# A three-stage tail of a network on one core: VectorE, ScalarE and GpSimd share out the interference arithmetic anew

### Which function is being tuned?

```python
attn_r = out_r @ Wo_r.T + bo_r
attn_i = out_i @ Wo_i.T + bo_i
R = jnp.einsum('bnd,ned->bne', attn_r, int_Wr) - jnp.einsum('bnd,ned->bne', attn_i, int_Wi)
I = jnp.einsum('bnd,ned->bne', attn_r, int_Wi) + jnp.einsum('bnd,ned->bne', attn_i, int_Wr)
Ri, Ii = (R[:, :, None, :], I[:, :, None, :])
Rj, Ij = (R[:, None, :, :], I[:, None, :, :])
phase = jnp.arctan2(Ii * Rj - Ri * Ij, Ri * Rj + Ii * Ij)
f = jnp.cos(phase) * strength[..., None]
sup_r = jnp.einsum('bijd,bjd->bd', f, R)
sup_i = jnp.einsum('bijd,bjd->bd', f, I)
```

### Which lines change?

In the output projection ScalarE writes the rounded part of each result and VectorE the low part, and both are stored: `attn` in device memory takes twice the bytes. The weights' staging place is now that of the first operand tile. In the interference stage `attn` comes already split in four chunks of 1 MB, and TensorE takes them chunk by chunk (state by state around the change of weights and in the last unit). GpSimd only sets constants there and issues the loads of the second half's weights. Its additions, the low parts of those weights and of two measurement matrices go to VectorE. ScalarE makes the 12 weighted terms of each unit, with the constants of the Newton step folded into the scale. VectorE works at the cosines of unit u between the magnitudes and the unit vectors of unit u+1. The results are held in one place instead of two. Apart from that, one measurement matrix is copied in device memory ahead of its load, and the semaphores of the encoders are cleared at the start of attention.

```diff
-        attn_sb = sb("attn_sb", [P, 2 * DK, NB])
-        wo_stage = attn_sb[:].rearrange("p (c k) x -> p c k x", c=2)
+        attn_sb = sb("attn_sb", [P, SLOTS, 2, KH, NB], F32R)
+        wo_stage = o_stage
...
-                if not first:
+                if first:
+                    sp.wait_ge(wo_split, c + 1)
+                else:
                     sp.wait_ge(o_split, 2 * (tile - 1) + c + 1)
...
+            def low_attn(tile, c):
+                for et in range(DK):
+                    hi, lo = (attn_sb[:, et // KH, part, et % KH, :] for part in range(2))
+                    dve.wait_ge(attn_rounded, FILLS * tile + DK * c + et + 1)
+                    dve.scalar_tensor_tensor(lo, banks[:, DK * c + et, :], wo_bias[:, c, et:et + 1],
+                                             hi.bitcast(F32), ALU.add, ALU.subtract) \
+                        .then_inc(bank_read, 1)
...
                 split(wo_stage[:, c, :, :], [w[:, c, :, :] for w in wts], wo_rounded, wo_split, c + 1)
+            for c in range(2):
                 split_o(0, c)
-            with dve.Fori(1, ROW_TILES) as tile:
+            dve.wait_ge(bias_loaded, 16)
+            with dve.Fori(0, ROW_TILES - 1) as tile:
                 for c in range(2):
-                    split_o(tile, c)
+                    low_attn(tile, c)
+                    split_o(tile + 1, c)
+            for c in range(2):
+                low_attn(ROW_TILES - 1, c)
...
+                for kh in range(2):
+                    act.wait_ge(attn_stored[kh], 16 * (2 * tile + c + 1))
+                    for et in range(KH * kh, KH * (kh + 1)):
+                        x = DK * c + et
+                        act.wait_ge(bank_full, FILLS * (tile + 1) + x + 1)
+                        act.activation(attn_sb[:, kh, 0, et % KH, :], banks[:, x, :], ACT.Identity,
+                                       bias=wo_bias[:, c, et:et + 1]).then_inc(attn_rounded, 1)
+                    act.wait_ge(attn_rounded, FILLS * tile + DK * c + KH * (kh + 1))
+                    act.wait_ge(bank_read, FILLS * (tile + 1) + DK * c + KH * (kh + 1))
+                    act.dma_start(scr["attn"][tile, c, kh],
+                                  attn_sb[:, kh, :, :, :].rearrange("p a k x -> p (a k x)").bitcast(F32)) \
+                        .then_inc(attn_stored[kh], 16)
 
...
+            def load_a(u, tile, first=False):
+                for x in range(CHUNKS):
                     if not first:
...
+                        if x < CHUNKS - 1:
+                            sp.wait_ge(chunk_used, (CHUNKS - 1) * (u - 1) + x + 1)
+                        else:
+                            sp.wait_ge(part_done, N * u)
+                    sp.dma_start(a_flat[:, x * DK * D:(x + 1) * DK * D], scr["attn"][tile, x // 2, x % 2]) \
+                        .then_inc(a_loaded[x], 16)
...
-            def low_a(unit_no, c):
-                for kh in range(2):
-                    hi, lo = (x[:, c, KH * kh:KH * (kh + 1), :] for x in a)
-                    pool.wait_ge(a_rounded, 4 * unit_no + 2 * c + kh + 1)
-                    pool.tensor_tensor(lo, a_stage[:, kh, :, :], hi.bitcast(F32), ALU.subtract) \
-                        .then_inc(a_split, 1)
...
-            def add_squares(unit_no):
...
-            def pair_zeros(unit_no):
...
+            for n in range(N):
+                for kh in range(2):
+                    int_w.load(pool, t["int_w"], 1, n, kh)
...
+            def by_chunk(u, j):
+                pe.wait_ge(ri_out, 2 * u + 2)
+                for x in range(CHUNKS):
+                    pe.wait_ge(a_loaded[x], 16 * (u + 1))
                     for n in range(N):
...
+                        last = chunk_of_state(u, j, x, n)
+                        if x == CHUNKS - 1:
+                            last.then_inc(part_done, 1)
+                        elif n == N - 1:
+                            last.then_inc(chunk_used, 1)
+            def by_state(u, j, half_begins=False):
+                pe.wait_ge(ri_out, 2 * u + 2)
+                for n in range(N):
+                    for x in range(CHUNKS):
+                        if n == 0:
+                            pe.wait_ge(a_loaded[x], 16 * (u + 1))
+                        if half_begins and x < 2:
+                            pe.wait_ge(int_w.split[x], N + n + 1)
+                        last = chunk_of_state(u, j, x, n)
+                        if x == CHUNKS - 1:
+                            last.then_inc(part_done, 1)
...
+                for j in range(2):
+                    by_chunk(2 * i + j, j)
+            by_chunk(TURN - 1, 0)
+            by_state(TURN, 1)
+            by_state(TURN + 1, 0, half_begins=True)
+            by_chunk(TURN + 2, 1)
+            with pe.Fori(TURN // 2 + 2, LAST // 2) as i:
+                for j in range(2):
+                    by_chunk(2 * i + j, j)
+            by_chunk(LAST - 1, 0)
+            by_state(LAST, 1)
...
-            def round_a(unit_no, c):
-                act.wait_ge(part_done, PARTS_DONE * unit_no + N * (c + 1))
-                for kh in range(2):
-                    act.wait_ge(a_loaded[kh], 16 * (2 * unit_no + c + 1))
...
+            def read(u, tile, j):
+                act.wait_ge(terms_done, u + 1)
+                flat = strength[:, bass.ds(tile, 1), :, :].rearrange("p t i j -> p (t i j)")
+                act.activation(s_raw[:, j, :, :].rearrange("p i j -> p (i j)"), flat, ACT.Copy)
+                act.activation(s_scaled[:, j, :, :].rearrange("p i j -> p (i j)"), flat, ACT.Copy,
+                               scale=1.0 / COS_SCALE).then_inc(s_ready, 1)
                 for pair in range(2):
                     states = slice(2 * pair, 2 * pair + 2)
...
+                    act.wait_ge(part_done, N * u + 2 * (pair + 1))
+                    if pair == 0:
+                        act.wait_ge(weighted_done, u + 1)
+                        act.wait_ge(inverse_done, u + 1)
...
+            def mark_zeros(u):
+                act.wait_ge(t_done, u + 1)
+                act.wait_ge(zeros_done, u + 1)
+                act.activation(zero[:].rearrange("p n e -> p (n e)"), newton, ACT.Relu,
+                               scale=-2.0 * COS_SCALE, bias=unity[:]).then_inc(zero_done, 1)
+            def weigh_pairs(u, j):
+                others = [[i for i in range(N) if i != m] for m in range(N)]
+                act.wait_ge(s_ready, u + 1)
+                act.wait_ge(cos_ready, u + 1)
+                for o in range(N - 1):
+                    for m in range(N):
+                        i = others[m][o]
+                        pair = cos[:, PAIRS.index((min(i, m), max(i, m))), :]
+                        s_im = s_scaled[:, j, i, m:m + 1]
+                        if o == 0:
+                            last = act.activation(terms[:, o, m, :], pair, ACT.Identity, scale=s_im,
+                                                  bias=s_raw[:, j, m, m:m + 1])
+                        else:
+                            last = act.activation(terms[:, o, m, :], pair, ACT.Copy, scale=s_im)
+                last.then_inc(terms_done, 1)
+            def iteration(u, next_tile, j):
+                read(u + 1, next_tile, 1 - j)
+                roots(u + 1)
+                weigh_pairs(u, j)
+                mark_zeros(u + 1)
...
+            def magnitudes(u):
+                dve.wait_ge(ri_out, 2 * u + 6)
+                dve.wait_ge(unit_done, u + 1)
+                dve.tensor_tensor(mag2[:], sq[:, :, 0, :], sq[:, :, 1, :], ALU.add) \
+                    .then_inc(mag2_done, 1)
+            def unit_vectors(u, j):
+                dve.wait_ge(newton_done, u + 1)
                 dve.tensor_tensor(newton, newton, mag2_flat, ALU.mult).then_inc(t_done, 1)
...
+                dve.scalar_tensor_tensor(mag2_flat, newton, 3.0, root, ALU.subtract, ALU.mult) \
+                    .then_inc(inverse_done, 1)
+                dve.wait_ge(inverse_done, u + 2)
+                dve.wait_ge(prods_done, u + 1)
+                dve.tensor_tensor(unit[:], ri[:, j, :, :, :], by_part(mag2[:]), ALU.mult) \
+                    .then_inc(unit_done, 1)
...
+            def cosines(u):
+                dve.wait_ge(unit_done, u + 2)
+                dve.wait_ge(sup_done, u + 1)
+                at = 0
                 for i in range(N - 1):
                     n = N - 1 - i
...
+                    last = dve.tensor_tensor(
                         prod[:, at:at + n, :, :], unit[:, i + 1:N, :, :],
...
+                        unit[:, i, :, :].unsqueeze(1).broadcast_to([P, n, 2, EH]), ALU.mult)
                     at += n
...
+                last.then_inc(prods_done, 1)
+                dve.wait_ge(zero_done, u + 2)
+                at = 0
+                for i in range(N - 1):
+                    n = N - 1 - i
+                    last = dve.tensor_tensor(zeros[:, at:at + n, :], zero[:, i + 1:N, :],
```

(207 more changed lines are left out.)

223 lines of the change are left out of this document (71 added, 152 removed).

### What does the profiler show before the change?

How to read it: one execution, slowest core, us unless ns; L and a number is a source line. 1 busy time by engine, 2 the same in 40 slices (tenths; PEclk the granted TensorE clock), 3 DMA queues, 4 the chain that set the end, 5 groups by cost and what they waited for, 6 DMA issues and landing times. The chain is left out here.

```text
span 3283.2 us, 35299 instructions
## 1 busy us (share of the span) xinstructions
PE 2975.1 (91%) x13136; PEld 2439.9 (74%) x13136; DVE 1403.7 (43%) x1133; ACT 951.9 (29%) x1188; POOL 1307.9 (40%) x766
## 2 busy tenths in 40 slices
PE   8999999999999999996999999997997765777397
PEld 6888887888888888885888888886886653565275
DVE  4333365433221030002333333333333997999725
ACT  2000011101121020002555565554323333333323
POOL 5555556555445454445100000000305676776300
PEclk9999999999999999998999999998999886888698
DMA  5222235323454252224011111102863222222100
GB/s 177 74 73 73 68 121 176 115 73 126 148 173 147 74 170 74 73 73 142 21 32 51 51 51 51 51 26 74 239 173 103 70 65 94 66 80 80 64 20 32
DMA packets 157266, 299.17 MB, mean 91 GB/s; under 512 B 14369, under 2 KB 51233, under 8 KB 155810
## 3 DMA queue, kind: packets, MB, share of 16 engines
q1 hardware_dynamic: 132194, 225.07, 22.8%
q10 hardware_dynamic: 22848, 69.21, 5.4%
q0 software_dynamic: 2176, 4.26, 0.5%
HBM read 208.32 MB, written 90.18 MB: 91 GB/s over the span
## 5 line engine op out<-in xcount | busy, mean ns | idle before, releaser
L217 PE MATMUL ps<-mov_hi,w_hi 128*128 128x512 f32 x2176 | 674.7, 391 | 19.1 <-DVE mov_lo L351 11.9
L217 PE MATMUL ps<-mov_hi,w_lo 128*128 128x512 f32 x2176 | 672.0, 390 | 0.0
L217 PE MATMUL ps<-mov_lo,w_hi 128*128 128x512 f32 x2176 | 671.7, 390 | 0.0
L193 POOL TENSOR_TENSOR w_hi<-w_stage,zeros 128x512 fp32r<-128x512 f32 x272 | 383.2, 1409 | 665.8 <-PE ps L217 507.6
L217 PEld LDWEIGHTS ps<-mov_hi,w_hi 128*128 128x128 f32 x2176 | 409.1, 188 | 109.2 <-issue 12.3
L217 PEld LDWEIGHTS ps<-mov_hi,w_lo 128*128 128x128 f32 x2176 | 409.7, 188 | 85.3
L217 PEld LDWEIGHTS ps<-mov_lo,w_hi 128*128 128x128 f32 x2176 | 409.5, 188 | 85.3
L196 POOL TENSOR_TENSOR w_lo<-w_stage,w_hi 128x512 fp32r<-128x512 f32 x272 | 425.0, 1562 | 21.3
L267 ACT ACTIVATE out_sb<-ps,bias_cols 128x1024 f32<-128x1024 f32 x68 | 76.0, 1118 | 1088.9 <-PE ps L217 1088.9
L1323 PE MATMUL ri_banks<-int_hi,a_hi 128*128 128x512 f32 x512 | 223.3, 436 | 158.1 <-POOL a_lo L1241 124.4
L882 POOL DMA_DIRECT2D int_stage<-in_int_w x8 | 5.9, 739 | 728.0 <-DVE o_lo L994 726.2
(11 more groups left out here) (231 smaller groups left out, 4856.6 us busy)
## 6 DMA issues: line engine op xcount, KB each, us to landing
w_stage<-in_w_enc SPq DMA_DIRECT2D x272, 256.0 KB, 2.9
u_scratch<-out_sb ACTq DMA_DIRECT2D x68, 512.0 KB, 2.6
a_stage<-attn_scratch SPq DMA_DIRECT2D x64, 512.0 KB, 3.6
load_sb<-u_scratch SPq DMA_DIRECT2D x32, 512.0 KB, 5.1
h_scratch<-load_sb ACTq DMA_DIRECT2D x32, 512.0 KB, 4.9
load_sb<-h_scratch SPq DMA_DIRECT2D x32, 512.0 KB, 4.6
o_scratch<-o_sb SPq DMA_DIRECT2D x64, 256.0 KB, 2.0
o_stage<-o_scratch SPq DMA_DIRECT2D x32, 512.0 KB, 6.5
```

The source lines that it names most:

```text
L193: pool.tensor_tensor(w[0][:, q, :], w_stage[:, q, :], zeros[:], ALU.add) \
L217: last = pe.matmul(ps[:, j, half * HALF:(half + 1) * HALF], w[wp][:, q, kk * P:(kk + 1) * P], mov[mp][:, k, half * HALF:(half + 1) * HALF] ...
```

### How fast was the old version?

| | before |
|---|---|
| median of 3 runs | 3283.33 us |
| span of the profiled execution | 3283.2 us |
| TensorE (matmul) busy | 2975.1 us, 91% |
| VectorE busy | 1403.7 us, 43% |
| ScalarE busy | 951.9 us, 29% |
| GpSimd busy | 1307.9 us, 40% |
| moved by DMA | 299.17 MB, mean 91 GB/s |
| first matmul of the interference stage starts | 2486.6 us |
| its last matmul on `attn` starts | 3034.4 us |
| its last transposition of an early tile starts | 3094.3 us |

### What was predicted before the run?

VectorE, slowed by GpSimd beside it, was taken to bound the interference stage. Minus 148 us there, plus 6 and 7 us in the projection, summed to minus 135: 3148 us, 8 times in 10 between 3112 and 3190.

### Faster or slower?

The edit saved 4.2% of the run time.

| | before | after |
|---|---|---|
| median | 3283.41 us (3283.21 to 3284.37, 4 runs) | 3146.2 us (3144.68 to 3148.03, 4 runs) |
| ratio | | 0.9581, 95% interval 0.9567 to 0.9594 |
| span of the profiled execution | 3283.2 us | 3145.1 us |
| VectorE busy | 1403.7 us | 1263.7 us |
| GpSimd busy | 1307.9 us | 904.3 us |

The span lost 138.1 us: the interference stage went from 607.7 to 467.5 us (-140.2), its start moved by +4.2 us, and the time behind it went from 188.9 to 186.8 us (-2.1).

The account below looks back on a forecast made before the run.

Parts of the forecast that it names:

- The price of the clean instructions: Interference stage, GpSimd silent: VectorE operations cost about 1.03 ns a column plus 0.17 us, so new work is 21.8 us a unit.
- hide ScalarE's weighing: Interference stage: the 12 weighing operations, estimated 5 us, move to ScalarE and hide behind 4.7 us of VectorE's unit vectors.
- first matmul of the projection, weights split first: Output projection: its first tile is loaded only after its weights are split, adding 6 us.
- projection, doubled stores: Output projection: doubled stores push the DMA share just over full while the weights load, adding 7 us.
- until VectorE's first full round: Start of the interference stage: 45 us pass before VectorE's first full round.
- 15 rounds: Steady interference stage: 15 rounds of 22.5 us each, gaps included, against about 34 us a unit before.
- splits of the second half's weights, with idle time: Interference stage, change of weights: 15.3 us of splits on VectorE plus about 20 us idle while weights pass one by one.
- splits of the measurement matrices: Interference stage: splitting the matrices, now on VectorE, takes 6.6 us.
- end, to the last transposition: End of the interference stage: 16 us of early tiles up to the last transpose.
- whole stage: Interference stage, first matmul to last transpose: about 460 us where it was 608, a gain of 148 us.
- two engines with nearly equal work: Steady interference stage: VectorE needs 22.5 us a unit with gaps, TensorE's 96 matmuls 21.9 us, so nearly the same period.
- The way to slower that was named: Both stages: attention traffic of 4.2 MB a unit starves TensorE, units stay at 34 us, projection grows 40 us: 3320 us; slower 0.03.

### Why was the prediction right?

**The main cause: VectorE no longer shares with GpSimd's arithmetic.** In the kernel before, VectorE was 99% busy through the interference stage, with 34.2 us of instructions for each of the 16 units and a period of 34.1 us. In the kernel after it has 21.8 us and a period of 24.1. Taking only GpSimd's arithmetic out of the kernel before (all but 8 columns of each place, VectorE's instructions untouched) brought it from 34.2 to 22.3 us and the whole kernel from 3283.08 to 3105.08 us. Adding to the kernel after 14 additions of 512 columns per unit on GpSimd, for which nothing waits, took it from 3146.2 to 3281.03 us, as slow as the kernel before; GpSimd was then busy for about as long as in that kernel (61.66 of 80 us against 59.77). The two together show it from both sides. All of the 12.4 us by which VectorE's work per unit shrank are contention, and its new list of work is by itself no shorter than the old. The 22.3 us without the arithmetic still hold about 1.1 us of loss beside the 8 columns (the 512-column product took 969 ns there and 684 in the kernel after, and six other groups were longer too), which puts the old list at about 21.3 us undisturbed, an estimate from these groups, against 21.8 us for the new. That the kernel without the arithmetic is faster than the real one is no contradiction: there nobody does GpSimd's share. The change gives the sum of squares and the pair marks to VectorE (3.3 us a unit: groups of 19.6 and 32.8 us over 16 units), adds two sums of terms, takes the weighing of the pairs' cosines off it (5.2 us, groups of 26.0 and 56.5 us over 16 units, with GpSimd's arithmetic cut) and makes the low parts of `attn` already in the projection.

The Trainium skill (SBUF — State Buffer, "Who interferes with whom") says that VectorE and GpSimd share one pair of ports as an exclusive lock that is held for a whole instruction, and that a VectorE instruction with two SBUF inputs contends with a GpSimd instruction that reads SBUF. The traces agree: beside 512-column additions on GpSimd the VectorE instructions lose 0.7 to 0.85 us each whatever their length, and those additions take 1902 ns at the median where the shortest took 1037. No run here tells the ports from something else that the two engines might share.

**The price of the clean instructions was right.** The prediction priced all new VectorE work by the lines that ran while GpSimd was idle (2292, 1218 and 692 ns for 2048, 1024 and 512 columns) and got 21.8 us a unit. Measured: 21.8.

**The order carries a second part.** The prediction let 4.7 us of the next unit's vectors hide ScalarE's weighing, estimated at 5 us; it takes 5.4 us (groups of 33.3 and 52.7 us over 16 units), and VectorE still waits 0.7 us for it in each round. With the unrolling undone (VectorE finishes unit u before it takes up unit u+1) and all else kept, the kernel took 3216.3 us: waits of 5.41 us for the terms and 2.31 us for the roots appeared and the period went from 24.1 to 29.35 us. So 70 us of the 137 hang on the unrolling too, but only in a kernel that has given the weighing to ScalarE; the order of the kernel before left VectorE no gap to fill.

**The sum of 3148 us against 3146.2 us is closer than its terms were, and that closeness is luck.** They stood as follows.

| term | predicted | measured |
|---|---|---|
| first matmul of the projection, weights split first | +6 us | +6.2 us (2296.9 to 2303.1) |
| projection, doubled stores | +7 us | 0 (176.3 us in both) |
| until VectorE's first full round | 45 us | 49.4 us (2490.8 to 2540.2) |
| 15 rounds | 337.5 us (22.5 each) | 357 us (23.8 each) |
| splits of the second half's weights, with idle time | 35.3 us | 27 us |
| splits of the measurement matrices | 6.6 us | 6.6 us |
| last unit | 20 us | 20.9 us |
| end, to the last transposition | 16 us | 6.5 us |
| whole stage | 460 us | 467.5 us |
| between projection and stage, and behind the stage | not in the sum | -2.0 us (13.4 to 11.4) and -2.1 us (188.9 to 186.8) |

The steady round is the term that was mis-sized most: 22.5 us were put down with 0.7 us for gaps, and it takes 24.1. The 1.6 us too little are a wait of 1.8 to 1.9 us in each round for the squares. ScalarE copies the matmuls' results of unit u+1 into one of two places (what the change holds in one place instead of two is the superposition's output), which VectorE frees only when it has weighted the results of unit u-1, late in its superposition; ScalarE stood 3.7 us a round in front of it (44.1 us in 12 waits), and it squares each pair behind its copy; VectorE's next round begins with the sum of those squares. With the squares made first, ahead of that wait, the period fell to 22.3 us and the kernel to 3126.72 us. The prediction read the loop as two engines with nearly equal work and did not follow the chain through the place.

The stores did not cost what their DMA share suggested. The share in the projection's first stretch rose from 0.86 to 0.98 and the rate from 232 to 311 GB/s. ScalarE did wait for its stores:

```profile
  DMA attn_scratch<-attn_sb: 43.0, 14
```

(The view of who waited for what at the projection's banks: total us, times.) These 43.0 us stayed in front of TensorE's eight banks, which hold a full tile of work, and did not reach it. Two errors inside the stage, the change of weights (-8.3) and the end (-9.5), went the other way and made up for most of the rounds (+19.5); the 7 us for the stores that did not come and the 4.1 us outside both stages made up for the rest.

The way to slower that was named, doubled attention traffic that starves TensorE, would have needed loads that come late. TensorE did wait for chunks, 22.4 us in all over 9 times, but in steady rounds a chunk of 1 MB landed 4.8 us after its issue (median) with the DMA share at 0.56, and with the squares first the loads keep pace with a round of 22.3 us.

### What carries over to other kernels?

Where VectorE is saturated, compare the same shape in two lines before counting instructions: if one runs at 3.7 us and its twin at 2.3 us and GpSimd is busy beside only the first, GpSimd's help may cost more than it gives, and moving its work onto VectorE itself can be the gain. Here it cost VectorE over 12 us a unit, and the part of it that VectorE took over costs 3.3. With no GpSimd instruction beside it, VectorE's work could be priced by the clean line, here to a tenth of a microsecond a unit. When two engines come out at nearly the same period, follow who frees each buffer around the loop before writing down the larger of the two: the wait is there, and reordering two instructions on a third engine can remove it.

### What did the runs show of the hardware that was not expected?

Beside one kind of GpSimd instruction the loss is a constant per VectorE instruction and not a share of its length. Beside 512-column additions on GpSimd, in steady rounds, three VectorE instructions of 768, 512 and 256 columns took 4.41 us instead of 1.89, which is 0.84 each, the addition of 1536 columns 2.59 instead of 1.75, and the multiply of 2048 columns 3.01 instead of 2.29: 0.7 to 0.85 us each, whatever their length. Short instructions suffer most by ratio: the 256-column weighing of the kernel before took 1450 ns beside GpSimd and 469 ns with its arithmetic cut. Beside GpSimd's longer instructions, in the kernel before, the loss was larger: 1.4 us for the 2048-column multiply, which began beside the 768-column pair mark, and 1.8 for the 1536-column addition, which ran beside the 1024-column subtractions and the squares' sum (3729 against 2292 ns, 3547 against 1751, means over 16 units).

```profile
2638.81 3.90 POOL L1247 TENSOR_TENSOR mag<-ri_squares 128x1024 f32<-128x1024 f32 x1
...
2659.13 7.70 POOL L1257 TENSOR_TENSOR pair_zeros<-ri_squares 128x768 f32<-128x768 f32 x3 [10.12 <-ACT ri_squares L1392]
```

```profile
2636.66 3.81 DVE L1479 TENSOR_TENSOR prod<-prod 128x1536 f32<-128x1536 f32 x1
...
2659.72 3.80 DVE L1468 TENSOR_TENSOR unit<-ri,mag 128x2048 f32<-128x2048 f32 x1
```

So the loss seems to follow GpSimd's instruction rather than VectorE's; no run varied that length alone. GpSimd pays too: its 512-column addition had a minimum of 1037 ns and a median of 1902 beside VectorE, and 16 columns took 0.27 us or 2.04 us.

The doubled stores were cheaper than their bytes: 16.78 MB in 8448 packets took 23.4% of the DMA engines over 196 us, and 33.56 MB in 4608 packets 41.1% over 200 us. Bytes went up by 2.0, engine time by 1.8. What part of it is the size of the packets and what part the load beside them was not separated.
